# The way from the last norm to the experts in shorter pieces, and the last expert's rows combined by one-hot matmuls

### What does this kernel compute?

```python
x = x + attention(layer_norm(x, ln1_w), c_attn_w, c_proj_w)
x_ln = layer_norm(x, ln2_w)
return x + moe(x_ln)                     # over all 756 tokens

def moe(x_flat, w_g, c_fc, c_proj_e):
    logits = x_flat @ w_g.T
    top_vals, top_idx = top_k(logits, 2)
    probs = softmax(masked to the two)
    slot = position of this (token, choice) among those of its expert, valid if slot < 190
    dispatched = einsum('tec,td->ecd', sec, x_flat)
    h = gelu(einsum('ecd,edh->ech', dispatched, c_fc), approximate=False)     # 192 -> 768
    out = einsum('ech,ehd->ecd', h, c_proj_e)                                 # 768 -> 192
    return einsum('tec,ecd->td', cb, out)                                     # cb: weight of the slot
```

### What was edited?

The norm, the transposes and the logits are split in tiles 0 to 3 and tiles 4 and 5; the counts take one matmul with the triangle and five with ones, over several tiles each; the one-hots are written in three pieces, of which each releases its matmuls; matmuls on the identity ("spin", in number as given) stand ahead of four waits and ahead of the last pair's transposes. The first expert's product follows its own two gathers; the next pair's transposes stand ahead of the second products; the last pair goes first product, second product, first product, second product. Expert 6's rows are scattered into a DRAM tensor of their own, where both choices share one row for a token, and expert 7's rows reach token order by a one-hot matrix on TensorE, in six banks ("cb"), from which VectorE adds them.

```diff
         for e in range(0, ME, 2):
-            ring.add([(("xt", e + s, c), "v") for s in range(2) for c in range(2)]
-                     + [(("fc", e + s, z), "s") for s in range(2) for z in range(4)]
-                     + [(("pj", e + s, c), "v") for s in range(2) for c in range(2)])
+            for s in range(2):
+                if e == 0:
+                    ring.add([(("xt", s, c), "v") for c in range(2)])
+                if e == ME - 2 and s == 1:
+                    ring.add([(("pj", e, c), "v") for c in range(2)])
+                ring.add([(("fc", e + s, z), "s") for z in range(4)])
+            if e + 2 < ME:
+                ring.add([(("xt", e + 2 + s, c), "v") for s in range(2) for c in range(2)])
+                ring.add([(("pj", e, c), "v") for c in range(2)])
+            ring.add([(("pj", e + 1, c), "v") for c in range(2)])
+        ring.add([(("cb", t), "v") for t in range(NT)])
...
+            sp.dma_start(tokens(y6d), zero[:, 0:NT, :]).then_inc(yd_z, 16)
...
-            sp.wait_ge(sca, 16 * NS)
+            sp.wait_ge(sca, 16 * (NS - 4))
             for u in range(2):
                 ts = slice(3 * u, 3 * u + 3)
                 for k in range(2):
                     sp.dma_start(yb[:, k, ts, :], tokens(yd[k * T:(k + 1) * T, :])[:, ts, :]).then_inc(y_in[u], 16)
+            sp.wait_ge(sca6, 32)
             for u in range(2):
                 ts = slice(3 * u, 3 * u + 3)
-                sp.wait_ge(hh, u + 1)
+                sp.dma_start(y6b[:, ts, :], tokens(y6d)[:, ts, :]).then_inc(y6_in[u], 16)
+            for u in range(2):
+                ts = slice(3 * u, 3 * u + 3)
+                sp.wait_ge(hh, 3 * u + 3)
                 sp.dma_start(tokens(out.rearrange("b n d -> (b n) d"))[:, ts, :], h[:, ts, :]).then_inc(stored, 16)
             sp.wait_ge(stored, 32)
...
-            def projected(i):
+            def projected(i, idle=0):
+                ps = take(("cp", i))
+                spin(ps, idle)
                 te.wait_ge(*ring.done(("yb", i)))
-                ps = take(("cp", i))
                 for q, t in enumerate(CP[i]):
                     mm = acc(ps[0:TT, q * D:(q + 1) * D], [(yT[0:DH, k, t * TT:(t + 1) * TT], cpw[:, k, :]) for k in range(2)])
                 mm.then_inc(bank_full, 1)
...
-            projected(B - 1)
-
-            tr_pairs("ln4", xn, 4 * NT)
-            te.wait_ge(*ring.done(("ln4", 2)))
-            ps = take("mr")
-            for t in range(NT):
-                mm = acc(ps[0:TT, t * 8:t * 8 + 8], [(xT[0:DH, k, t * TT:(t + 1) * TT], wg[:, k, :]) for k in range(2)])
-            mm.then_inc(bank_full, 1)
+            projected(B - 1, 4)
+
+            def logits_of(ts):
+                for t in ts:
+                    te.wait_ge(*ring.done(("ln4", t // 2)))
+                    mm = acc(pm[0:TT, t * 8:t * 8 + 8], [(xT[0:DH, k, t * TT:(t + 1) * TT], wg[:, k, :]) for k in range(2)])
+                return mm
+            tr_pairs("ln4", xn, 4 * NT, groups=range(0, 2))
+            pm = psum[ring.bank("mr")]
+            te.wait_ge(*ring.free("mr"))
+            logits_of(range(0, 4))
+            tr_pairs("ln4", xn, 4 * NT, 4, groups=range(2, 3))
+            logits_of(range(4, 6)).then_inc(bank_full, 1)
             ps = take("cs")
+            spin(ps, 12)
             te.wait_ge(sel_r, 1)
-            for t in range(NT):
-                mm = acc(ps[0:TT, t * 8:t * 8 + 8], [(tones[:, :], selb[:, q, :]) for q in range(t)] + [(tri[:, :], selb[:, t, :])])
+            te.matmul(ps[0:TT, 0:48], tri[:, :], selb[:, :, :], start=True, stop=False)
+            for q in range(NT - 1):
+                mm = te.matmul(ps[0:TT, 8 * (q + 1):48].rearrange("p (t n) -> p t n", n=8), tones[:, :],
+                               selb[:, q, :].unsqueeze(1).to_broadcast([TT, NT - 1 - q, 8]), start=False, stop=q == NT - 2)
             mm.then_inc(bank_full, 1)
             ps = take("ix")
-            te.wait_ge(oh_r, 1)
-            acc(ps[0:CT, 0:3 * NS], [(ohj[:, z, :], ohi[:, z, :, :]) for z in range(2 * NT)]).then_inc(bank_full, 1)
+            spin(ps, 12)
+            for z in range(2 * NT):
+                if z % 4 == 0:
+                    te.wait_ge(oh_r, z // 4 + 1)
+                mm = te.matmul(ps[0:CT, 0:3 * NS], ohj[:, z, :], ohi[:, z, :, :], start=z == 0, stop=z == 2 * NT - 1)
+            mm.then_inc(bank_full, 1)
...
+            def gathered(e, idle=0):
+                for c in range(2):
+                    ps = take(("xt", e, c))
+                    spin(ps, idle if c == 0 else 0)
+                    te.wait_ge(gat[2 * e + c], 16)
+                    for k in range(2):
+                        mm = te.transpose(ps[0:DH, k * CT:(k + 1) * CT], xg[:, 2 * e + c, k * DH:(k + 1) * DH], ident[0:CT, 0:CT])
+                    mm.then_inc(bank_full, 1)
...
             for e in range(0, ME, 2):
                 for s in range(2):
-                    for c in range(2):
-                        ps = take(("xt", e + s, c))
-                        te.wait_ge(gat[2 * (e + s) + c], 16)
-                        for k in range(2):
-                            mm = te.transpose(ps[0:DH, k * CT:(k + 1) * CT], xg[:, 2 * (e + s) + c, k * DH:(k + 1) * DH], ident[0:CT, 0:CT])
+                    if e == 0:
+                        gathered(s, 16 * (1 - s))
+                    if e == ME - 2 and s == 1:
+                        second(e)
+                    first(e + s)
+                if e + 2 < ME:
+                    for s in range(2):
+                        gathered(e + 2 + s)
+                    second(e)
+                second(e + 1)
+            te.wait_ge(oh7_r, 2)
+            ps = [take(("cb", t)) for t in range(NT)]
+            for c in range(2):
+                te.wait_ge(*ring.done(("pj", ME - 1, c)))
+                for t in range(NT):
+                    mm = te.matmul(ps[t][0:TT, 0:D], oh7[:, c, t * TT:(t + 1) * TT], yo[:, NS - 2 + c, :], start=c == 0, stop=c == 1)
+                    if c == 1:
                         mm.then_inc(bank_full, 1)
...
+            ac.wait_ge(var_ready, 7)
+            ac.activation(rstd[:, 0:4], rstd[:, 0:4], ACT.Sqrt).then_inc(std_ready, 1)
             yb_out(B - 1)
-            ac.wait_ge(var_ready, 7)
-            ac.activation(rstd[:, 0:NT], rstd[:, 0:NT], ACT.Sqrt).then_inc(std_ready, 1)
-            evac_scaled("ln4", 1)
+            evac_scaled("ln4", 1, range(0, 2))
+            ac.wait_ge(var_ready, 8)
+            ac.activation(rstd[:, 4:6], rstd[:, 4:6], ACT.Sqrt).then_inc(std_ready, 1)
+            evac_scaled("ln4", 1, range(2, 3))
...
+            row_variance(range(0, 4))
             normalise(B - 1)
+            norm_rows(range(0, 4), 7)
             add_projected(B - 1)
-            own()
-            layernorm(7, h2, xn, stats=False)
+            row_variance(range(4, 6))
+            norm_rows(range(4, 6), 8)
...
+            ps = full("cs")
+            ve.tensor_tensor(pay[:, :, 0, :], ps[0:TT, 0:48].unsqueeze(1).to_broadcast([TT, 2, 48]),
+                             pick[:, :, :, :].rearrange("p k t n -> p k (t n)"), ALU.mult).then_inc(emptied_v, 1)
             ve.wait_ge(*ring.done("cs"))
+            st(ve.tensor_reduce(prd[:, 0, :].rearrange("p (k t) -> p k t", k=2), pay[:, :, 0, :].rearrange("p k (t n) -> p k t n", n=8), X, ALU.add))
...
-            own()
-            ve.memset(red[:, :], 0.0).then_inc(oh_r, 1)
+            for z in range(0, 2 * NT, 4):
+                ve.tensor_tensor(ohj[:, z:z + 4, :], bc(rank[:, z:z + 4], [TT, 4, CT]), iota[:, 0:CT].unsqueeze(1).to_broadcast([TT, 4, CT]),
+                                 ALU.is_equal).then_inc(oh_r, 1)
...
             st(ve.tensor_scalar(fidx[:, :], ps[0:CT, NS:2 * NS], -BIG, BIG, ALU.mult, ALU.add))
             own()
             ve.tensor_tensor(row[:, :], fidx[:, :], ps[0:CT, 0:NS], ALU.add).then_inc(row_r, 1)
+            st(ve.tensor_tensor(late[:, :], fidx[:, NS - 4:NS], ps[0:CT, NS - 4:NS], ALU.add))
             ve.tensor_copy(wslot[:, :], ps[0:CT, 2 * NS:3 * NS]).then_inc(emptied_v, 1)
             ve.wait_ge(*ring.done("ix"))
+            own()
+            st(ve.tensor_scalar(wrap[:, :], late[:, :], float(T), -float(T), ALU.is_ge, ALU.mult))
+            own()
+            st(ve.tensor_tensor(late[:, :], late[:, :], wrap[:, :], ALU.add))
+            own()
+            ve.tensor_copy(row6[:, :], late[:, 0:2]).then_inc(row_r, 1)
+            ve.wait_ge(*loaded("tok7"))
+            for c in range(2):
+                ve.tensor_scalar(oh7[:, c, :], tokens7, late[:, 2 + c:3 + c], None, ALU.is_equal).then_inc(oh7_r, 1)
...
+            for s in range(2):
+                rows_in(s)
             for e in range(0, ME, 2):
-                for s in range(2):
-                    for c in range(2):
-                        ps = full(("xt", e + s, c))
...
+                if e + 2 < ME:
+                    for s in range(2):
+                        rows_in(e + 2 + s)
```

(132 more changed lines are left out.)

3 lines of the change are left out of this document (removed).

### What does the profiler show before the change?

The page is one execution under the profiler, slowest core; times in us unless marked ns, Lnnn a source line. Parts: engine busy times, 40 slices in busy tenths (PEclk is TensorE's granted clock), DMA queues, the critical chain, the costliest instruction groups (busy, mean ns, idle before and its releaser), DMA issues.

```text
span 596.7 us, 9208 instructions
## 1 busy us (share of the span) xinstructions
PE 521.0 (87%) x3549; PEld 455.2 (76%) x3549; DVE 243.7 (41%) x680; ACT 182.6 (31%) x341; POOL 83.9 (14%) x83
## 2 busy tenths in 40 slices
PE   6989989989999999999999978999999663899990
PEld 4658879555798999999999857876666362799990
DVE  2571934163656233333333489543443243122202
ACT  2142532232553534344432251412321430211120
POOL 0020000010000222222021001210000102752220
PEclk9997857895998999999999999999996955699996
DMA  9850000000000221212224110020000020355414
GB/s 306 227 153 1 2 1 0 1 1 1 0 1 2 79 100 67 83 49 99 99 99 119 40 41 1 1 79 1 3 1 1 1 78 8 81 164 167 145 40 122
DMA packets 19807, 36.75 MB, mean 62 GB/s; under 512 B 6721, under 2 KB 13969, under 8 KB 18748
## 3 DMA queue, kind: packets, MB, share of 16 engines
q1 hardware_dynamic: 17212, 34.34, 18.3%
q0 software_dynamic: 2560, 1.93, 1.3%
HBM read 32.59 MB, written 4.07 MB: 61 GB/s over the span
## 4 chain that ended last, share of the span: by engine, by line
PE 48%; issue 27%; DVE 15%; POOL 5%; DMA 2%; ACT 2%; SPq 0%; POOLq 0%; DVEq 0%; ACTq 0%
PE bank L463 34%; POOL wB L1741 4%; PE bank L549 1%; DVE big L1599 1%; PE bank L788 1%; PE bank L827 1%; DMA big<-yd 1%; DVE lg L1484 1%; DVE big L1598 1%; DVE big L1474 1%; PE bank L468 1%; PE bank L481 1%; PE bank L623 1%; DVE big L1285 1%; PE bank L591 1%
## 5 line engine op out<-in xcount | busy, mean ns | idle before, releaser
L463 PE MATMUL bank<-raw,big 128*126 128x192 f32 (+1 forms) x480 | 80.0, 326 | 0.0
L463 PEld LDWEIGHTS bank<-raw,big 128*126 128x126 f32 (+1 forms) x480 | 78.2, 178 | 0.0
L463 PE MATMUL bank<-xS,wA 128*128 128x378 f32 x288 | 66.7, 339 | 0.8 <-POOL wB L1741 0.8
L1458 DVE TENSOR_TENSOR big<-bank,big 128x378 f32<-128x378 f32 x48 | 26.5, 551 | 65.6 <-PE bank L463 48.8
L463 PEld LDWEIGHTS bank<-xS,wA 128*128 128x128 f32 x288 | 51.1, 189 | 1.9 <-issue 1.9
L1741 POOL TENSOR_TENSOR wB<-raw,wA 128x768 fp32r<-128x768 f32 x16 | 28.8, 1822 | 151.9 <-ACT wA L1047 151.9
L463 PE MATMUL bank<-xS,wB 128*128 128x378 f32 x192 | 48.8, 335 | 0.0
L468 PE MATMUL bank<-ident 128*128 128x128 f32 x306 | 38.6, 288 | 4.7 <-ACT lg L1070 4.0
L1053 ACT ACTIVATE big<-bank 128x378 f32<-128x378 f32 x48 | 23.2, 487 | 63.1 <-PE bank L463 63.1
L468 PEld LDWEIGHTS bank<-ident 128*128 128x128 f32 x306 | 37.8, 204 | 5.6 <-ACT lg L1070 4.5
L463 PE MATMUL bank<-big,raw 96*128 96x190 f32 x192 | 34.3, 341 | 2.4 <-issue 2.4
(11 more groups left out here) (368 smaller groups left out, 837.1 us busy)
## 6 DMA issues: line engine op xcount, KB each, us to landing
raw<-in_fgu SPq DMA_DIRECT2D x8, 1152.0 KB, 5.0
raw<-in_mfc SPq DMA_DIRECT2D x8, 576.0 KB
raw<-in_mpj SPq DMA_DIRECT2D x8, 576.0 KB, 4.6
big<-in_w SPq DMA_DIRECT2D x5, 576.0 KB, 6.4
raw<-in_fdn SPq DMA_DIRECT2D x8, 288.0 KB, 5.2
big<-in_p SPq DMA_DIRECT2D x3, 432.0 KB, 4.4
yd<-big SPq DMA_DIRECT2D x1, 1134.0 KB
xd<-xn SPq DMA_DIRECT2D x2, 567.0 KB
```

The lines of the kernel that those rows point to most:

```text
L463: mm = te.matmul(o, l, r, start=first and k == 0, stop=last and k == len(pairs) - 1)
L1458: ve.tensor_tensor(aT[s][:, m, u * HALF:(u + 1) * HALF], ps[:, 0:HALF], sg[:, 3 * u + m, :], ALU.mult).then_inc(emptied_v, 1)
```

### What were the times without the change?

| what | before |
|---|---|
| time, median of 3 runs | 604.61 us (604.30 to 605.12) |
| the profiled execution's own time | 598.55 us |
| its span in the profile | 596.7 us |
| TensorE busy, of the span | 521.0 us (87%) |
| VectorE busy | 243.7 us (41%) |
| GpSimd busy | 83.9 us (14%) |
| chain that ended last, by engine | PE 48%, issue 27%, DVE 15%, POOL 5% |

### What did the forecast say?

The prediction took the part from the last projection to the end as one chain that bounds the gain: 4 + 1.5 + 0.5 + 2.7 + 1.5 - 0.8 + 2.4 + 7.5, some 19 us, less 2, giving 587 us, range 582 to 593.

### Did it help?

Change in run time: -2.9%.

The kernel takes 588.57 us after the change (median of 10 runs, 582.40 to 598.23) and 604.86 us before it (10 runs, 600.42 to 616.51). The medians lie 16.3 us apart. The ratio is 0.971, with a 95% interval of 0.9662 to 0.9757: 17.5 us less, 14.7 to 20.4 us by the interval. Some executions run a few per cent longer at a lower granted clock; the ratio leaves them out, and the profile of the change is of such a one (610.43 us, span 608.6), with the clock at 0.50 from 470 to 500 us, in the last part of the attention (its quads) ahead of the changed part.

The account below looks back on a forecast made before the run.

Parts of the forecast that it names:

- Norm and logits: After the last projection: two thirds of the logits run beside it and the last norm covers two tiles, about 4 us less.
- Counts and slot table: Routing: table matmuls start on the first third of the one-hots, 1 to 2 us; counts take 6 matmuls for 21, 0.5 us.
- Two gathers instead of four ahead of the first product: Before the experts: the first product waits for two gathers, issued about 1.5 us apart, and starts about 2.7 us earlier.
- First products: First experts: idle matmuls hold the clock up and shorten the first product's 10.40 us by up to 2 us.
- a stall of 0.8: First experts: a new wait ahead of expert 1's product, costing 0.8 us.
- Experts: Pair boundaries: the next pair's rows are transposed ahead of the second products, so three pauses of 0.79 us go, 2.4 us.
- End: After the last matmul: 15.2 us become about 4.5 us of one-hot matmuls and an add, then 3.1 us; 7.5 us less.
- Idle matmuls that outlast their wait: Where idle matmuls fill waits: some run longer than the wait, so 2 us are taken off the summed gain.
- The strongest way to slower: End: expert 6's scatter and read-back land after the last product, idle matmuls run slow; near 606 us; slower given 0.04.

### Why was the prediction right, and where it was not?

It said 587 us, from 582 to 593, as a sum over the stages; 588.57 us was measured. The main cause is what it said: the part behind the last projection is one chain, and both its ends became shorter. With the end alone put back as it was (all rows scattered, then all read back), the time from the last product to the end of the kernel went from 8.1 to 14.9 us, and the way from the last projection to the end grew by 4.9 and 6.9 us over two profiles of the change; with norm, logits and routing put back and the idle matmuls left out, the time from the last projection to the end of the slot table was 27.0 us, for 20.1 us with the idle matmuls alone left out and about 20 us in the change, and the whole way was 6.1 us longer than without the idle matmuls and 6.7 and 8.7 us longer than in the change. The two stages, 6.8 and about 7 us, make up most of the 17.5 us. That the sum came out so close is in part luck: counts and table gave more than their terms, the experts and, in one profile, the first products less. The whole way from the last projection to the end went from 121.92 us to 106.46 and 104.42 us in two profiles of the change. The terms, one by one, with both profiles:

- **Norm and logits, about 4 us: right.** 12.01 us became 8.32 and 7.97; without the idle matmuls it was 7.01.
- **Counts and slot table, 2 us: right in kind, undersized.** 14.96 us became 11.21 and 12.27. Without the idle matmuls, at the lower clock level throughout, it was 13.13, and with the end put back, where the table ran at the lower level too, 13.07; so the shorter pieces alone give 1.8 us and the clock the rest. The larger gain is the profile in which the clock stayed up and the table took 2.23 us; where it fell in the table, that took 3.29 us.
- **Two gathers instead of four ahead of the first product, 2.7 us: right.** 10.10 us became 7.7, so 2.4 us, and 7.82 with norm, logits and routing put back.
- **First products, up to 2 us from the idle matmuls less a stall of 0.8: this step failed in one of two profiles.** It took for granted that the clock, once up, would still be up when the product starts. The two first products took 12.66 us in one profile (10.20 before) and 9.51 in another, a gain of 0.7 us as forecast. In the first, the clock stood at 1.00 through the gathers and the first transposes (0.99 from 528 to 529 us) and at 0.50 from 529 us on, where the product begins. The product's time goes with what TensorE did just before. With 1.39 and 1.50 us idle ahead of the first transposes the first product took 7.25 and 7.37 us, with no idle matmuls at all 7.03 and 7.47, with 0.26 us idle 5.78, and with none 4.11 us, in the second profile of the change and in the run with more idle matmuls. In that last run the idle matmuls made the product start 2.0 us later. The order of these seven profiles fits a clock that falls after the gap, but does not show the gap to be the cause: in the two with 4.11 us the clock had also fallen within the slot table and come up again during the idle matmuls. Ahead of the slot table the same gap went with either level: after 2.35 us idle the table took 2.23 us in the change, after 2.36 us it took 4.07 us with the end put back. What makes the clock fall stays open. The stall was 0.96 us.
- **Experts, 2.4 us from the transposes of the next pair: oversized; 1.0 and 0.7 us measured.** From the first products to the last second product 59.48 us became 58.51 and 58.82. The three waits of 0.79 us went as forecast. The step that was missed is what the new order of the last pair, first product, second product, first product, second product, does: each second product now follows its own first product and waits 0.47 us, until the last Gelu on ScalarE is through, twice. A third wait came and went: in one profile of the change and in the run with more idle matmuls, expert 5's first product waited for its weights, 0.49 us in the former; their load took 7.79 and 7.73 us. In four other runs (the end put back, expert 7's rows scattered, no idle matmuls, norm to routing put back) the stage took 57.75 to 57.94 us, a gain of 1.5 to 1.7 us.
- **End, 7.5 us: right, 7.1 measured.** 15.17 us became 8.05 and 8.15. The forecast took the one-hot matmuls and the early read-back as one thing. With expert 7's rows scattered and read back, and the others' still read early, the end took 13.2 us: the early read-back brings 1.7 us, the matmuls 5.1. The chain of that run has a last scatter of 2.75 us and a read-back of 3.98 us, which stand one after the other.
- **Idle matmuls that outlast their wait, 2 us taken off: right in kind, 1.0 to 1.9 us measured in one group.** The four ahead of the last pair's transposes took 1.91 us in one profile of the change and 0.99 in the other, while the rows that the transposes read were ready before these matmuls ended; without any idle matmuls the transposes followed the logits at once. Four more stand ahead of the last projection and outside the stages: it began 1.24 and 0.40 us after its input was ready, 0.15 us without them. At the counts and the table the idle matmuls gave back 0.9 to 1.9 us. From the last projection to the end, 106.98 us without any stand against 106.46 and 104.42 with them, 0.5 to 2.6 us in all.

The strongest way to slower was that expert 6's scatter and read-back outlast the last product. They held nothing up: the read-back of expert 6's rows was issued at 596.95 us and its first add began at 600.92, right behind the scaling of expert 7's last rows and with no wait for the transfer; the last product had ended at 600.55 us. How much earlier the transfer had landed is not shown.

The Trainium skill, page "DMA: Bandwidth & Descriptors", section "Anatomy of one DMA — SWDGE (gpsimd) path", gives a transfer issued by GpSimd a fixed part of about 2.0 us and a small part by bytes; for a tile of 95 x 192 float32, 73 KB, its fit makes 2.17 us, an estimate. The traces agree in kind: 2.32 us for the last scatter before the change, 2.38 with the end put back and 2.75 with expert 7's rows scattered. For gathers of tiles of the same size they do not agree: the one that the chain waited for took 3.25 us before the change and 3.36 us in it, and the measurement decides.

### What carries over to other kernels?

At the end of a chain, count the transfers that follow one another before their bytes: putting the last eighth of the rows in order by matmuls saved 5.1 us, reading the other seven eighths back early only 1.7. Idle matmuls are worth little where the wait they fill has no fixed length: where they ended 1.39 us before the wait did, the product behind it ran at the lower level (7.25 us for 4.11), and those that began at the lower level ran past the wait (the product started 2.0 us later). Where a last step is reordered so that its product follows at once on its own input, look for the engine in between, which was hidden before: here ScalarE's Gelu, 0.47 us twice.

### What did the runs show of the hardware?

TensorE's granted clock was at its lower level for a whole stretch in which the engine was busy 92% of the time by the records (470 to 490 us of the change's profile: 18.30 of 20 us busy, clock 0.50), in the last part of the attention, with many small matmuls among others (17 rows by 61 or 189 columns, 61 by 61); in the second profile of the same kernel the stretch from 400 to 450 us, also of the attention, was busy 47.13 of 50 us at 1.00. What set the level there is not shown. Executions of the same kernel on the same chip lay between 580.27 and 593.28 us, with a mean granted clock of 0.926 in the shortest and 0.902 in the longest, and the end of the last projection between 477.68 and 502.14 us in two profiles. Two of the stages behind it agreed to a tenth of a microsecond in these two profiles: 7.70 and 7.71 us from the slot table to the first product, 8.05 and 8.15 us at the end. The counts with the table and the first products, where the clock differed, were 1.06 and 3.15 us apart.

GpSimd issued the gathers 1.50 us apart in the kernel before, each 1.19 us of its time with 0.30 us between; two of them left out ahead of the first product gave 2.4 us.
